# A fused attention and expert layer: attention opened after chunk 0, the other chunks turned among the maxima

### Which function is being tuned?

```python
x = x + attn(layernorm(x), Wq, Wk, Wv, Wp)          # x is 2048 x 256, float32
x = x + ffn(layernorm(x), gate_w, w_gate_up, ...)   # 16 experts, top 2, and a shared expert
...
def _L0_attn_ref(x, Wq, Wk, Wv, Wp):                # 16 query heads, 4 key/value heads, head size 16
    Q = apply_rope(heads(x @ Wq.T)); K = apply_rope(heads(x @ Wk.T)); V = heads(x @ Wv.T)
    scores = einsum('bkgtd,bksd->bkgts', Qg, K) * scale
    scores = where(causal, scores, finfo.min)
    attn = softmax(scores)
    out = einsum('bkgts,bksd->bkgtd', attn, V)
    return out @ Wp.T
```

### What was edited?

Only the ten head pairs of chunk 0 are turned before attention opens. The projections, rotations and splits of chunks 2 and 3 stand between those turnings; the other 30 turnings are put in ORDER between the maxima, each up to 12 pieces before the first piece that needs it, and they take a bank of the ring like a piece. Three of the 40 banks (all of chunk 0) are copied out by VectorE, 37 by ScalarE. The bf16 parts are written in place, in the part of `big` where the turned rows of the same pair and chunk will stand, eight slots of 16 values a tile, of which the seventh holds the ones of the keys. ScalarE makes each distinct part once, for all 20 heads of a chunk in one instruction, GpSimd copies the repeated ones, and VectorE subtracts over a whole chunk. ScalarE applies the first normalisation in place of VectorE. The ring's one semaphore becomes one a bank. 16 maxima are issued before unit 0's shift and 10 more beside it, before the first score; before, maxima were issued from the turning of chunk 2 on.

```diff
...
+FIRST_STACKS = [8, 0, 1, 2, 3, 9, 4, 5, 6, 7]
+def stacks_of(n):
+    u, hh, r, k = PIECES[n]
+    c, g = UNITS[u]
+    return [(k, (HQ + g) // 2), (c, (GH * g + hh) // 2)]
+STACK_QUEUE = []
+for n in range(len(PIECES)):
+    for cf in stacks_of(n):
+        if cf[0] and cf not in [x[1] for x in STACK_QUEUE]:
+            STACK_QUEUE.append((n, cf))
 def engine_order():
...
+    STACK_LEAD = 12
+    FIRST_AHEAD, TO_FIRST_SHIFT = 10, 4
+    waiting = list(STACK_QUEUE)
...
     def take_piece(now):
         nonlocal taken
+        if waiting and waiting[0][0] <= taken + STACK_LEAD:
+            order.append(("stack", *waiting.pop(0)[1]))
+        while waiting and waiting[0][0] <= taken:
+            order.append(("stack", *waiting.pop(0)[1]))
         order.append(("max", taken))
         taken += 1
         u = PIECES[taken - 1][0]
...
     now = -100.0
-    quota = 0.0
-    for c in range(PREP, NCH):
-        for f in range(NFILL):
-            order.append(("stack", c, f))
-            take_later(now)
-            if c > PREP or f:
-                quota += EACH_FILL
-            while quota > 0 and taken < PIECES_TO[DEEP - 1]:
-                quota -= work[taken]
-                take_piece(now)
-            now += FILL
-    order.append(("ones",))
+    F = FIRST_STACKS
+    order += [("qkv", 2, 0), ("qkv", 2, 1), ("cast_h", 1), ("stack", 0, F[0]), ("qkv", 2, 2), ("sub1", 1),
+              ("stack", 0, F[1]), ("qkv", 2, 3), ("turn_xn", 3), ("rotate", 2, 0), ("rotate", 2, 1), ("rotate", 2, 2),
+              ("rotate", 2, 3), ("stack", 0, F[2]), ("stack", 0, F[3]), ("cast_m", 1), ("stack", 0, F[4]),
+              ("take_v", 2), ("rotate", 2, 4), ("sub2", 1), ("stack", 0, F[5]), ("qkv", 3, 0), ("stack", 0, F[6]),
+              ("cast_h", 2), ("qkv", 3, 1), ("stack", 0, F[7]), ("sub1", 2), ("qkv", 3, 2), ("stack", 0, F[8]),
+              ("cast_m", 2), ("qkv", 3, 3), ("stack", 0, F[9]), ("sub2", 2)]
+    for n in range(4):
+        order.append(("rotate", 3, n))
+        take_piece(now)
+    order += [("take_v", 3), ("rotate", 3, 4), ("cast_h", 3), ("open",)]
     while taken < PIECES_TO[0]:
         take_piece(now)
-    take_later(now, ("shift", 0))
+    order += [("sub1", 3), ("cast_m", 3)]
+    for n in range(FIRST_AHEAD):
+        take_piece(now)
+        if n == TO_FIRST_SHIFT:
+            take_later(now, ("shift", 0))
+    order.append(("sub2", 3))
     order.append(("score", 0, 0))
     order.append(("score", 0, 1))
...
+RING_OPEN = sum(1 for e in ORDER[:ORDER.index(("open",))] if e in set(USES))
 RING_END = USES.index(("turn", len(UNITS) - 1))
-BANK = {e: n % RBANKS if n < RING_END else 1 + n % 2 for n, e in enumerate(USES)}
+BANK = {e: n % 2 if n < RING_OPEN else n % RBANKS if n < RING_END else 1 + n % 2 for n, e in enumerate(USES)}
 USE = {e: n for n, e in enumerate(USES)}
-BEFORE = {e: max([0] + [i + 1 for i in range(n) if BANK[USES[i]] == BANK[e]]) for e, n in USE.items()}
...
+NTH = {e: sum(1 for i in range(n + 1) if BANK[USES[i]] == BANK[e]) for e, n in USE.items()}
+ON_DVE = [("stack", 0, FIRST_STACKS[i]) for i in (0, 6, 8)]
...
+        heads = big[:, :].rearrange("p (h t) -> p h t", h=HQ + HK)
+        def parts(c):
+            return heads[:, :, CW * c:CW * c + CW].rearrange("p h (i s d) -> p h i s d", i=CT, s=SPARE)
+        def part_of(c, h0, h1, slot):
+            return parts(c)[:, h0:h1, :, slot, :]
...
+        rc, qk0 = (scratch[:, i * RQ:(i + 1) * RQ].rearrange("p (i h d) -> p i h d", i=CT, d=D) for i in range(2))
+        xnT = [scratch[:, 2 * RQ + i * CT * KC * P:2 * RQ + (i + 1) * CT * KC * P].rearrange(
+            "p (i k t) -> p i k t", i=CT, k=KC) for i in range(2)]
+        qk = [qk0, *later_qk]
...
+        def by_head(c, h0, h1):
+            return qk[c][:, :, h0:h1, :].rearrange("p i h d -> p h i d")
...
-            pool.wait_ge(consts, 18)
-            pool.memset(Ks[KROW:P, :, 0:T - CW], 1.0).then_inc(ones_set, 1)
-            pool.wait_ge(ones_set, 1)
-            splits = 0
+            pool.memset(heads[:, HQ:, :].rearrange("p h (i s d) -> p h i s d", i=NT, s=SPARE)[:, :, :, NP_, :], 1.0
+                        ).then_inc(consts, 1)
+            pool.wait_ge(consts, 19)
+            def copy_h(c):
+                pool.wait_ge(cast_h, c + 1)
+                for slot in (2, 4):
+                    pool.tensor_copy(part_of(c, 0, HQ, slot), part_of(c, 0, HQ, 0)).then_inc(copied_parts, 1)
+                for slot in (3, 5):
+                    pool.tensor_copy(part_of(c, HQ, HQ + HK, slot), part_of(c, HQ, HQ + HK, 0)).then_inc(copied_parts, 1)
+            def copy_m(c):
+                pool.wait_ge(cast_m, c + 1)
+                pool.tensor_copy(part_of(c, 0, HQ, 3), part_of(c, 0, HQ, 1)).then_inc(copied_parts, 1)
+                pool.tensor_copy(part_of(c, HQ, HQ + HK, 2), part_of(c, HQ, HQ + HK, 1)).then_inc(copied_parts, 1)
+            copy_h(0)
+            copy_m(0)
             for e in ORDER:
-                if e[0] == "ones":
...
-                    pool.memset(Ks[KROW:P, :, T - CW:T], 1.0).then_inc(ones_set, 1)
-                    pool.wait_ge(ones_set, 2)
+                if e[0] == "cast_h":
+                    copy_h(e[1])
+                elif e[0] == "cast_m":
+                    copy_m(e[1])
...
+            def apply(c):
+                act.wait_ge(ln_step2, 6 * c + 6)
+                for i in range(CT * c, CT * c + CT):
+                    act.activation(xn[:, i, :], x_sb[:, i, :], ACT.Identity, bias=nmr[:, i:i + 1],
+                                   scale=rstd[:, i:i + 1]).then_inc(xn_ready, 1)
...
-            def first_part(c, i):
+            def first_cast(c):
                 act.wait_ge(rope_step, 5 * c + 5)
-                if c >= 2:
...
-                src = qk[c % 2]
-                act.activation(part_of(Qn, c, i, slice(0, 3)), src[:, i, 0:HQ, :].unsqueeze(2).to_broadcast([P, HQ, 3, D]),
-                               ACT.Copy).then_inc(qpart, 1)
-                act.activation(part_of(Kn, c, i, slice(0, 6, 3)), src[:, i, HQ:, :].unsqueeze(2).to_broadcast([P, HK, 2, D]),
-                               ACT.Copy).then_inc(kpart, 1)
-                act.activation(part_of(Kn, c, i, slice(5, 6)), src[:, i, HQ:, :].unsqueeze(2), ACT.Copy).then_inc(kpart, 1)
...
-            def second_parts(c):
-                act.wait_ge(split_step, 2 * CT * c + CT)
-                for i in range(CT):
-                    act.activation(part_of(Qn, c, i, slice(3, 5)), res[:, i, 0:HQ, :].unsqueeze(2).to_broadcast([P, HQ, 2, D]),
-                                   ACT.Copy).then_inc(qpart, 1)
-                    act.activation(part_of(Kn, c, i, slice(1, 6, 3))[:, :, 0:2], res[:, i, HQ:, :].unsqueeze(2).to_broadcast([P, HK, 2, D]),
-                                   ACT.Copy).then_inc(kpart, 1)
...
+                act.activation(part_of(c, 0, HQ + HK, 0), by_head(c, 0, HQ + HK), ACT.Copy).then_inc(cast_h, 1)
+            def second_cast(c):
+                act.wait_ge(sub1, c + 1)
+                act.activation(part_of(c, 0, HQ + HK, 1), by_head(c, 0, HQ + HK), ACT.Copy).then_inc(cast_m, 1)
...
             root(0)
+            apply(0)
             take_xnT(0)
-            for c in range(1, NCH):
-                root(c)
+            root(1)
...
             take_xnT(1)
-            values(0)
-            for i in range(CT):
-                first_part(0, i)
-            second_parts(0)
...
+            take_v(0)
+            first_cast(0)
+            apply(3)
+            second_cast(0)
+            take_xnT(2)
+            take_v(1)
...
             for e in ORDER:
-                if e[0] == "stack":
-                    stack_step(e[1], e[2])
+                if e[0] == "stack" and e not in ON_DVE:
+                    _, c, f = e
+                    rows, h0 = (KROW, 2 * f) if 2 * f < HQ else (SROW, 2 * f)
+                    act.wait_ge(ring_ready, USE[e] + 1)
+                    act.activation(heads[0:rows, h0:h0 + 2, CW * c:CW * c + CW],
+                                   ps[0:rows, BANK[e], :].bitcast(BF16).rearrange("p (h t) -> p h t", h=2),
+                                   ACT.Copy).then_inc(ring_used[BANK[e]], 1)
...
             def finish_normalise(c):
-                t0, t1 = CT * c, CT * c + CT
-                newton(slice(t0, t1), std_done, c + 1, ln_step2, 5 * c)
-                dve.wait_ge(ln_step2, 5 * c + 5)
-                for i in range(t0, t1):
-                    dve.tensor_scalar(xn[:, i, :], x_sb[:, i, :], mv[:, i, 0:1], rstd[:, i:i + 1],
-                                      ALU.subtract, ALU.mult).then_inc(xn_ready, 1)
+                t = slice(CT * c, CT * c + CT)
+                newton(t, std_done, c + 1, ln_step2, 6 * c)
+                dve.wait_ge(ln_step2, 6 * c + 5)
+                dve.scalar_tensor_tensor(out=nmr[:, t], in0=mv[:, t, 0], scalar=-1.0, in1=rstd[:, t],
+                                         op0=ALU.mult, op1=ALU.mult).then_inc(ln_step2, 1)
...
```

(234 more changed lines are left out.)

97 lines of the change are left out of this document (26 added, 71 removed).

### What did one profiled run look like?

How to read it: one execution, slowest core, us unless ns; L and a number is a source line. 1 busy time by engine, 2 the same in 40 slices (tenths; PEclk the granted TensorE clock), 3 DMA queues, 4 the chain that set the end, 5 groups by cost and what they waited for, 6 DMA issues and landing times.

```text
span 787.5 us, 12869 instructions
## 1 busy us (share of the span) xinstructions
PE 715.8 (91%) x4221; PEld 356.4 (45%) x4222; DVE 563.7 (72%) x1550; ACT 415.2 (53%) x638; POOL 162.5 (21%) x262
## 2 busy tenths in 40 slices
PE   5587789898999999999999998979999999999994
PEld 4365533333333333423333332433367667777772
DVE  7876879798998898898889776766225844444427
ACT  1577853464766566576566764658733322222220
POOL 4000131201010101010010101001100057777730
PEclk8777879999999999999999998999999999999996
DMA  6000000000000000000000000000086023333428
GB/s 206 1 1 1 1 3 2 1 2 1 1 2 27 2 0 1 1 1 1 28 2 1 1 2 1 2 1 0 29 328 139 1 68 101 106 100 100 104 87 282
DMA packets 15001, 34.30 MB, mean 44 GB/s; under 512 B 2475, under 2 KB 9291, under 8 KB 14731
## 3 DMA queue, kind: packets, MB, share of 16 engines
q1 hardware_dynamic: 8323, 19.19, 7.4%
q0 software_dynamic: 4512, 12.33, 5.2%
q10 hardware_dynamic: 2112, 2.10, 0.8%
HBM read 23.05 MB, written 10.35 MB: 42 GB/s over the span
## 4 chain that ended last, share of the span: by engine, by line
PE 71%; DVE 15%; ACT 5%; issue 5%; DMA 1%; POOL 1%; SPq 0%; DVEq 0%; POOLq 0%; ACTq 0%
PE ps L1377 16%; PE ps L1337 14%; PE ps L1362 11%; PE ps L1452 7%; DVE part L1047 5%; PE ps L1485 5%; PE ps L1265 3%; PE ps L1209 3%; ACT probs L749 3%; DVE unread L1051 2%; PE ps L1313 2%; PE ps L1303 2%; PE ps L1400 2%; PE ps L1228 2%; PE ps L1438 1%
## 5 line engine op out<-in xcount | busy, mean ns | idle before, releaser
L749 ACT ACTIVATE probs<-ps 128x1024 f32<-128x1024 f32 (+3 forms) x320 | 269.2, 896 | 169.2 <-PE ps L1362 168.6
L1047 DVE TENSOR_REDUCE part<-ps 128x1 f32<-128x512 f32 x384 | 254.5, 686 | 42.9 <-PE ps L1337 39.3
L1337 PE MATMUL ps<-big 96*128 96x512 bf16 (+3 forms) x640 | 208.0, 364 | 18.5 <-DVE part L1047 9.1
L1362 PE MATMUL ps<-big 99*128 99x512 bf16 (+3 forms) x640 | 167.6, 352 | 2.9 <-ACT probs L749 2.3
L1377 PE MATMUL ps<-probs,V 128*32 128x512 f32 (+3 forms) x1280 | 152.8, 550 | 7.9 <-POOL probs L585 7.9
L1337 PEld LDWEIGHTS ps<-big 96*128 96x128 bf16 x640 | 61.5, 99 | 189.2 <-DVE part L1047 89.4
L1051 DVE CUSTOM_DVE_ANT_0 unread<-ps,maskq 128x128 f32<-128x128 f32 (+3 forms) x256 | 120.4, 484 | 18.4 <-PE ps L1337 15.4
L1362 PEld LDWEIGHTS ps<-big 99*128 99x128 bf16 x640 | 57.6, 99 | 63.1 <-ACT probs L749 22.4
L568 POOL CAST M<-neg 128x16 bf16<-128x16 f32 x16 | 4.0, 252 | 348.0 <-DVE neg L1059 348.0
L585 POOL TENSOR_SCALAR_AFFINE_SELECT probs<-probs 128x512 f32<-128x512 f32 x64 | 40.3, 634 | 149.7 <-ACT probs L749 149.7
L1452 PE MATMUL ps<-big,probs 128*128 x188 | 63.4, 459 | 0.0
(11 more groups left out here) (164 smaller groups left out, 713.7 us busy)
## 6 DMA issues: line engine op xcount, KB each, us to landing
big<-wgu SPq DMA_DIRECT2D x1, 5632.0 KB
xn<-ys SPq DMA_DIRECT2D x16, 256.0 KB, 5.1
big<-wdn SPq DMA_DIRECT2D x1, 2816.0 KB
x_sb<-x SPq DMA_DIRECT2D x4, 512.0 KB, 6.1
xd<-xn ACTq DMA_DIRECT2D x4, 512.0 KB, 3.0
out<-x_sb SPq DMA_DIRECT2D x8, 256.0 KB, 3.9
big<-shift_rows SPq DMA_DIRECT2D x64, 3.0 KB
probs<-xd,tok_i POOLq DMA_INDIRECT x47, 2.8
```

What stands on the lines that cost most here:

```text
L749: act.activation(probs[:, m % PSLOT, 2 * h:2 * h + 2, lo:CW], ps[:, SCB + 2 * h:SCB + 2 * h + 2, lo:CW], ACT.Exp, scale=SCALE).then_inc(ex ...
L1047: dve.tensor_reduce(part[:, u % DEEP, hh, r, k:k + 1], src, AX.X, ALU.max).then_inc(ring_used, 1)
L1337: pe.matmul(bank[:, 0:w], Qs[0:KROW, GH * g + hh, t:t + P], Ks[0:KROW, g, CW * k:CW * k + w], start=True, stop=True).then_inc(ring_ready, 1)
L1362: s = pe.matmul(ps[:, SCB + 2 * h + q, lo:CW], Ks[0:SROW, g, P * j:P * j + P], Qs[0:SROW, GH * g + 2 * h + q, CW * c + lo:CW * (c + 1)], s ...
```

### How fast was the old version?

| what | value |
|---|---|
| time, median of 3 (lowest to highest) | 792.98 us (792.54 to 793.29) |
| the profiled execution: its time, its span | 789.32 us, 787.5 us |
| busy over the span: TensorE, VectorE, ScalarE, GpSimd | 715.8, 563.7, 415.2, 162.5 us |
| granted TensorE clock, mean | 0.949 |
| first matmul of a score in the trace | 104.5 us |

### What was expected?

Attention was taken as bound by TensorE; ahead of it, 37 us idle less 24 us staying left 13 us, less about 3 us of new waits: 10 us off. Likeliest time 782 us, range 773 to 791 us.

### Did it help?

New time over old: 1.0087, so slower.

The changed kernel took 799.62 us (796.78 to 802.93, six runs) against 793.13 us for the kernel before in the same runs: ratio 1.0087, 95% interval 1.006 to 1.0114. It is slower by about 6.9 us.

A forecast was written before the change was run, and what follows sets the result against it.

The forecast's parts named there:

- The first score starts near 75 us instead of 104.5: Start of attention: first score forecast near 75 us, from 104.5 us, since only chunk 0 is turned by then.
- 37 us of TensorE idle time ahead of 160 us: Up to 160 us: TensorE idle 29.6 + 7.7 = 37.3 us, claimed to be all the change can win.
- The 24 us of the sum: Idle time forecast to stay: about 14 us in the head, about 10 us in rotation, first shift and its transfer.
- The sum: Forecast's reckoning up to 160 us: 37 - 24 = 13 us won, about 3 us new waits, 10 us off.
- The work moves and doesn't vanish: Around attention's start: 22 us of turning and 13 us of maxima (some 40, 0.33 us each) move; 30 us earlier isn't gain.
- VectorE doesn't become the limit: VectorE: fewer, larger subtractions and most copies given away, so it was claimed not to limit; no size given.
- The turnings' time moves and isn't lost: Turnings cost TensorE 29.7 us; three quarters, 22 us, was to go behind attention's start, less at a full clock.
- 3 us of new waits: Ring banks held while ScalarE empties them between two exponentials, 1.014 us a bank: about 3 us against the gain.
- Attention itself is bound by TensorE's stream: From 160 to 566 us: TensorE busy 388.1 of 406 us at clock 0.99, with scores, values and maxima.
- The strongest way to the other side: ScalarE's 27 bank copies, 27 us, ahead of exponentials and maxima stall TensorE; later maxima run late: 797 us; slower, chance 0.09.

### Why was the prediction wrong?

The main cause of the loss is the turnings between the steps of attention. A turning is eight transposes of TensorE into one of the three PSUM banks that the maxima share, and a copy of about 1.02 us by ScalarE. In units 4 to 15 (chunks 2, 3 and 1) the changed kernel has 21 of them and takes 423.0 us. With all 30 later turnings put into the block of 86 maxima just behind the first score, and nothing else altered, these units take 406.0 us, and the kernel goes from 0.87% slower than before to 0.17% slower: 5.6 us of the 6.9 us lost. A turning among the steps costs 0.81 us, and in the block less (14.3 us for 21, in an execution 5 us above that kernel's median).

What the 0.81 us consist of is only partly shown. By the records of units 4 to 15, TensorE has 14.5 us more busy time with the 21 turnings, of which their transposes are 12.9 us, and 2.5 us more idle time, with 3.8 us of waits for ScalarE's copies in it. But with the transposes of the 24 late turnings done twice, the kernel grew by only 6.8 us for 14.7 us of matmuls, and in chunk 2 by nothing. With their 24 copies done twice it grew by 21.6 us. So a bank held longer costs nearly its whole time, and more matmuls cost less than theirs; what one transpose and one copy cost as they stand wasn't measured apart.

- "The first score starts near 75 us instead of 104.5." Right: 70.7 us.
- "37 us of TensorE idle time ahead of 160 us, of which 24 stays, so 13 us are won." This is the step that failed first. At the end of chunk 0 TensorE had been idle for 37.2 us before the change (165.6 less 73.94 and 54.41 busy) and for 32.1 us after it (162.5 less 47.41 and 82.98): 5.1 us were won, not 13. The 24 us of the sum are about what is idle ahead of the first score, 23.3 us. The sum put the idle time of chunk 0's own units at nothing, and that is another 8.8 us.
- "The work moves and doesn't vanish", so that TensorE's busy time stays as it is. It didn't. By the end of chunk 0 TensorE was busy for 130.4 us where it had been for 128.4, with 21 turnings still to come. The moved maxima took up what those gave back. Turnings and maxima up to the end of chunk 0, first before the change, then after (busy us, mean ns):

```profile
L1337 PE MATMUL ps<-big 96*128 96x128 bf16 (+3 forms) x139 | 46.7, 384 | 8.9 <-DVE part L1051 5.6 <-DVE part L1047 2.4
```

```profile
L1331 PE MATMUL ps<-big 96*128 96x128 bf16 (+3 forms) x152 | 60.6, 457 | 13.3 <-DVE part L1056 5.9 <-ACT big L732 3.6 <-ACT V L680 1.9
L1321 PE MATMUL ps<-identb,big 128*96 128x128 bf16 (+1 forms) x152 | 14.7, 255 | 1.1 <-ACT big L732 1.0
```

The sum took 0.33 us a maximum, from the kernel before, and had some 40 of them move; by the lists 25 do (51 stood ahead of the first score, now 26), into a stretch whose granted clock is 0.50 from 57 to 127 us. The sum also needs VectorE: a maximum of 512 columns is a reduction of 0.69 us there, and in the old preparation these lay beside other work, VectorE being busy for 81.9 us of its 104.5.
- "VectorE doesn't become the limit." Wrong in the second half of the block. From 95 to 120 us it is busy for 24.0 of 25 us. With unused matmuls added, the granted clock there rose from 0.50 to 1.0 and VectorE did 64 instructions instead of 63; the kernel gained 3 us. So the half clock is not the main loss either. Nor is the block as such: with its maxima dealt out over chunk 0, that chunk ended 8 us earlier with 25 fewer of them done, the next took 14.6 us more, and the kernel was 6 us slower.
- "The turnings' time moves and isn't lost, against 3 us of new waits." TensorE waited for ScalarE's copies for 3.8 us in units 4 to 15 and for 2.5 us in units 0 to 3, twice the forecast but a small part of the error. The larger one: chunk 0 ended only 3.1 us earlier with 19 of the 40 pairs turned, and the other 21 cost 17 us in the units behind it. Over the whole span TensorE's idle time fell by 3.2 us (71.7 to 68.5) and its busy time rose by 13.1 (715.8 to 728.9). The matmuls of the maxima alone rose from 208.0 to 221.0 us.
- "Attention itself is bound by TensorE's stream", with 388.1 of 406 us busy. Not throughout: 64 more transposes in chunk 2, where TensorE was shown busy for 96%, took no time.
- "The strongest way to the other side: TensorE stalls behind nearly each of ScalarE's 27 copies, 797 us." The time is near, 799.62 us, and the copies do matter, as their doubling shows. But TensorE doesn't stall behind nearly each: in units 4 to 15 it waited 7 times, for 3.8 us in all. That the price of this way came so near is in part luck. The later turnings, all copied by ScalarE, are 30 and not 27.

What stays open: whether the early opening could win at all if VectorE had less to do, for instance by splitting the maxima's reductions between engines. This wasn't tried, and neither were the other parts of the change (parts written in place, GpSimd's copies, the normalisation on ScalarE) without the early opening. With every pair turned before the steps and the clock of the block held up, the kernel is just as fast as before (1.0000, 0.998 to 1.002), and at the end of chunk 2, with the same work done, it stands at 311.3 us against 310.8. So the 34 us of earlier opening won nothing. That the maxima had filled the preparation's slack before is the likely reason, argued from the busy times and not shown by a run.

### What carries over to other kernels?

Before pulling a stage forward, ask what filled the time that it is pulled into, and count the moved work on every engine that it needs, at the clock that the new place shows: here 34 us of earlier start bought 3 us, because the maxima that had stood in the preparation now stood together in a stretch where VectorE was busy for 24.0 of 25 us and TensorE ran at half clock. A filler placed in a dense stream isn't priced by its matmuls; if it borrows a buffer from a short ring and a busy engine empties it, count the whole hold (0.81 us a turning here, and 0.90 us for each further copy of about a microsecond). Compare variants where they have done the same work: a stage that ends 8 us earlier with 25 maxima fewer has won nothing. When a pacing rule has a floor in its divisor, print the order that it makes at the edges: the block of 86 maxima was to be seen there.

### What did the runs show of the hardware?

A GpSimd instruction can be held up by VectorE. The first step of the maximum's split, 16 elements a row, usually took 0.25 us and took 1.44 us here, beside a subtraction of VectorE with two SBUF inputs (start us, length us):

```profile
62.78 1.44 POOL L614 CAST M<-neg 128x16 bf16<-128x16 f32 x1 [2.00 <-DVE neg L1066]
...
64.60 0.25 POOL L618 CAST M<-nd 128x16 bf16<-128x16 f32 x1
```

```profile
62.63 1.48 DVE L860 TENSOR_TENSOR early<-early,big 128x1280 f32<-128x1280 f32 x1
```

Equal copies of the parts by GpSimd took from 1.03 to 2.56 us (durations min/median/max in ns):

```profile
L591 POOL COPY big<-big x8: 1030/1040/2556, 22.1 to 59.1; 128x1024 bf16<-128x1024 bf16 x8
```

Another of that size took 2.61 us beside two subtractions of VectorE with two SBUF inputs:

```profile
49.83 2.61 POOL L597 COPY big<-big 128x1024 bf16<-128x1024 bf16 x1 [1.70 <-ACT big L690]
50.00 1.21 DVE L866 TENSOR_TENSOR big<-early,big 128x1024 bf16<-128x1024 f32 x1
51.13 0.41 DVE L868 TENSOR_TENSOR big<-early,big 128x256 bf16<-128x256 f32 x1
```

The Trainium skill, "SBUF — State Buffer", section "Who interferes with whom", says that a VectorE instruction with two SBUF inputs contends with a GpSimd instruction that reads SBUF, and calls the shared ports an exclusive lock. By that rule the cast should end just after the subtraction, at 64.1 us, and the trace agrees: it ends at 64.22. It lies on the way to the first score; whether it costs time wasn't tested.

The granted clock fell to 0.50, its lower level of 1.2 GHz, after TensorE had been busy for 2.4 of 7 us (50 to 57 us), and stayed there until about 127 us although TensorE is shown as busy for 49.6 of 56 us. Two unused matmuls of 128 columns a maximum brought it to 0.86 from 71 to 95 us and to 1.00 from there on. The Trainium skill, "TensorE: Matmul & The Clock Gate", section "What's actually happening", describes a gate with these two levels that activity opens; the trace agrees. TensorE's busy time at the half clock was no sign that it bound the stretch: from 95 to 120 us VectorE did 63 instructions at 0.50 and 64 at 1.00.
